# A three-layer interaction network in 32 tiles: ScalarE's roundings, GpSimd's products of layer 0 and one prologue matmul are placed elsewhere

## What was changed

Three of ScalarE's four roundings go from groups 6, 8 and 9 to 11, 12 and 13. GpSimd's product 4 goes from the end of the second pair to the first pair, behind its third addition. For T = 2, which tile 0 prepares, GpSimd makes all seven products, straight from `xa`, and ScalarE's copy and VectorE's four products for T = 2 fall away. One matmul whose result is not used is put between the shift matmuls and layer 0 of tile 0 in the prologue. The other lines fit the counts of the semaphores to this.

```diff
-Z0_POOL_AT = {(1, 4): 4, (2, 0): 5, (3, 0): 6}
+Z0_POOL_AT = {(0, 3): 4, (2, 0): 5, (3, 0): 6}
 FIRST_Z0_POOL_AT = {(0, 2): 4, (0, 3): 5, (0, 4): 6}
+SECOND_Z0_POOL_AT = {(1, 3): (0,), (1, 4): (1, 4), (2, 0): (2, 5), (3, 0): (3, 6)}
 LOW_Z0_AT = {(1, 0): (0, 1), (1, 2): (2,), (1, 3): (3,)}
-HIGH_Z0_AT = {4: 0, 6: 1, 8: 2, 9: 3}
+HIGH_Z0_AT = {4: 0, 11: 1, 12: 2, 13: 3}
 HIGH_W0_AT, LOW_W0_AT = 22, 86
-SECOND_LEFT_AT = 34
-SECOND_Z0_DVE_AT = {130: 0, 136: 1, 142: 2, 148: 3}
...
         def z0_count(e, i):
 
-            return (i - 1) * N_Z0[e] + (K0 if e == DVE else 0) if i > 0 else 0
+            made = [K0, N_Z0[DVE], 0] if e == DVE else [0, N_Z0[POOL], K0]
+            return sum(made[:i]) + max(i - len(made), 0) * N_Z0[e]
...
             def operand0(i, v, q):
 
-                if i == 0 and (v, q) in FIRST_Z0_POOL_AT:
-                    z0_product(1, FIRST_Z0_POOL_AT[v, q])
-                if i + 2 < TILES:
-                    if i + 2 >= SPLIT0_FROM:
-                        for j in LOW_Z0_AT.get((v, q), ()):
-                            z0_low_half(i + 2, j)
+                if i == 0:
+                    if (v, q) in FIRST_Z0_POOL_AT:
+                        z0_product(1, FIRST_Z0_POOL_AT[v, q])
+                    for j in SECOND_Z0_POOL_AT.get((v, q), ()):
+                        z0_product(2, j)
+                elif i + 2 < TILES:
+                    for j in LOW_Z0_AT.get((v, q), ()):
+                        z0_low_half(i + 2, j)
                     if (v, q) in Z0_POOL_AT:
                         z0_product(i + 2, Z0_POOL_AT[v, q])
...
-                    if n == (SECOND_LEFT_AT if first else LEFT_AT) and i + 2 < TILES:
+                    if n == LEFT_AT and SPLIT0_FROM <= i + 2 < TILES:
                         left0(i + 2)
...
-                z0_at = SECOND_Z0_DVE_AT if first else Z0_DVE_AT
...
-                    if n in z0_at and i + 2 < TILES:
-                        z0_product(i + 2, z0_at[n])
+                    if n in Z0_DVE_AT and SPLIT0_FROM <= i + 2 < TILES:
+                        z0_product(i + 2, Z0_DVE_AT[n])
...
-                if i > 0 and j >= SPLIT0:
+                if i == 2:
+                    pe.wait_ge(z0_ready[POOL], z0_count(POOL, 3))
+                elif i > 0 and j >= SPLIT0:
                     pe.wait_ge(z0_ready[POOL], z0_count(POOL, i) + j - SPLIT0 + 1)
...
             for j in range(FIRST_SPLIT):
                 shift_fields(j)
+            keep_busy(1)
             pe.wait_ge(w0_summed, 2)
             for j in range(K0):
                 layer0(0, j)
```

More of the change, by code:

```diff
@@ L502, in left0 @@
                 wait_left(act, i)
-                act.wait_ge(pl_ready[0], i if i < SPLIT0_FROM else i - 1)
+                act.wait_ge(pl_ready[0], max(i - 1, 1))
                 act.wait_ge(z0_ready[DVE], z0_count(DVE, i))
@@ L761, in z0_product @@
             def z0_product(i, j):
-                dve.wait_ge(xa_ready, i)
+                dve.wait_ge(xa_ready, max(i - 1, 1))
                 wait_x0(dve, i)
```

## The computation

```python
def _cin_forward(x, ws, bs):
    b, m, D = x.shape
    prev = x
    logit = []
    for k in range(len(ws)):
        h = prev.shape[1]
        z = jnp.einsum('bmd,bhd->bdmh', x, prev).reshape(b, D, m * h)
        t = jnp.einsum('bdc,co->bdo', z, ws[k]) + bs[k]
        t = jnp.transpose(t, (0, 2, 1))
        norm = jnp.sqrt(jnp.sum(t * t, axis=(-2, -1), keepdims=True))
        t = t / norm
        logit.append(t)
        prev = t
    return jnp.sum(jnp.concatenate(logit, axis=1), axis=-1)
```

## Where the time went without the edit

| | |
|---|---|
| Median of 3 runs | 1986.13 us (1985.9 to 1989.47) |
| Profiled execution | 1987.3 us, span 1985.5 us, mean granted clock 0.997 |
| TensorE matmul busy | 1967.3 us, 99% |
| GpSimd busy | 1781.5 us, 90% |
| VectorE busy | 1735.1 us, 87% |
| ScalarE busy | 1583.8 us, 80% |
| HBM | 68.91 MB read, 35 GB/s over the span |

### Its profile

One profiled execution on the slowest core, in us unless ns is written; L12 is line 12 of the kernel. 1 busy time (PEld: TensorE's weight loads), 2 busy tenths in 40 slices (PEclk: granted clock), 3 DMA queues, 4 the chain that ended last, 5 costly groups with the idle time before them and its releaser, 6 DMA issues. The chain is left out here.

```text
span 1985.5 us, 35163 instructions
## 1 busy us (share of the span) xinstructions
PE 1967.3 (99%) x8654; PEld 1574.8 (79%) x8654; DVE 1735.1 (87%) x5952; ACT 1583.8 (80%) x5403; POOL 1781.5 (90%) x1114
## 2 busy tenths in 40 slices
PE   9999999999999999999999999999999999999997
PEld 5778878877888778788787887788877878878886
DVE  7988899888898888988889988889888899888898
ACT  5878788787887778887878878788877788787786
POOL 5899999999899999999999999989999999999887
PEclk9999999999999999999999999999999999999999
DMA  8222012211122210222101122102212012220000
GB/s 216 42 40 42 12 35 42 43 40 26 20 42 42 41 40 5 43 43 41 41 17 29 43 42 40 32 13 43 42 41 42 8 38 42 41 42 5 4 5 2
DMA packets 57694, 72.73 MB, mean 37 GB/s; under 512 B 18134, under 2 KB 27975, under 8 KB 57491
## 3 DMA queue, kind: packets, MB, share of 16 engines
q1 hardware_dynamic: 56031, 70.04, 16.9%
q10 hardware_dynamic: 1460, 0.46, 0.1%
HBM read 68.91 MB, written 1.57 MB: 35 GB/s over the span
## 5 line engine op out<-in xcount | busy, mean ns | idle before, releaser
L538 ACT ACTIVATE products<-inner,xrow 128x128 f32<-128x128 f32 x4985 | 1419.6, 379 | 356.0 <-PE inner L933 353.5
L751 DVE SCALAR_TENSOR_TENSOR w0t<-inner,xrow,w0t 128x128 f32<-128x128 f32 x4608 | 1301.5, 342 | 168.9 <-PE inner L933 160.5
L931 PE MATMUL inner<-wh,ph 128*128 128x512 f32 (+1 forms) x2560 | 1047.4, 409 | 2.3 <-ACT ph L523 1.3
L409 POOL TENSOR_TENSOR wide<-wide,products 128x1024 f32<-128x1024 f32 x383 | 887.4, 2317 | 125.1 <-ACT products L538 98.5
L933 PE MATMUL inner<-wh,pl 128*128 128x512 f32 (+1 forms) x2560 | 987.9, 386 | 0.0
L932 PE MATMUL inner<-wl,ph 128*128 128x512 f32 (+1 forms) x2560 | 986.5, 385 | 0.0
L931 PEld LDWEIGHTS inner<-wh,ph 128*128 128x128 f32 x2560 | 482.5, 188 | 135.0 <-ACT products L538 20.6
L932 PEld LDWEIGHTS inner<-wl,ph 128*128 128x128 f32 x2560 | 481.8, 188 | 108.2 <-issue 24.1
L933 PEld LDWEIGHTS inner<-wh,pl 128*128 128x128 f32 x2560 | 480.3, 188 | 93.6
L409 POOL TENSOR_TENSOR wide<-products 128x1024 f32<-128x1024 f32 x128 | 307.8, 2405 | 23.7 <-ACT products L538 19.5
L421 POOL TENSOR_TENSOR wide<-wide 128x512 f32<-128x512 f32 x128 | 165.9, 1296 | 7.6
(11 more groups left out here) (58 smaller groups left out, 836.7 us busy)
## 6 DMA issues: line engine op xcount, KB each, us to landing
x<-x SPq DMA_DIRECT2D x62, 546.0 KB
x<-x SPq DMA_DIRECT2D x31, 468.0 KB
xa<-x SPq DMA_DIRECT2D x96, 78.0 KB
xrow<-xr SPq DMA_DIRECT2D x64, 78.0 KB, 3.5
ws<-w SPq DMA_DIRECT2D x8, 512.0 KB, 10.5
out<-outb SPq DMA_DIRECT2D x96, 16.0 KB, 1.4
ws<-w SPq DMA_DIRECT2D x2, 448.0 KB, 12.6
x<-x SPq DMA_DIRECT2D x2, 234.0 KB
```

The lines of the kernel that those rows point to most:

```text
L409: nc.gpsimd.tensor_tensor(wide[:, 0:n], before, product_pair(v, q)[:, 0:n], ALU.add).then_inc(adds, 1)
L538: ins = nc.scalar.activation(products[:, n % PRODUCT_SLOTS, cols], inner[POOL][n % ODD_SLOTS][:, cols], ACT.Copy, scale=xrow[layer - 1][:, ...
L751: ins = nc.vector.scalar_tensor_tensor(to, source, scalar, sum_, ALU.mult, ALU.add)
L931: nc.tensor.matmul(to, ph[k][:, rows], high, start=True, stop=False)
```

## Timing with the edit

New time over old: 0.9935, so faster.

With the change the kernel takes 1974.67 us (median of 4 runs, 1972.78 to 1976.14) against 1986.02 us before; the ratio is 0.9935, 95% interval 0.9923 to 0.9947. It is faster by about 11 us.

The account below looks back on a forecast made before the run. The prediction took TensorE, busy 99% of the span, to bound the kernel. Its terms, 1986.1 - 20 (steady tiles) - 1.7 (prologue) + 1 (tile 0), gave 1965.4; it said 1966 us, range 1960 to 1976.

Parts of the forecast that it names:

- The roundings: Steady tiles, groups 8 and 10: matmuls wait for products delayed by ScalarE's roundings; moving these gains 0.39 us per tile.
- The product: Steady tiles, transposes after the second pair: 0.68 us falls to 0.38 once GpSimd's 1.33 us product moves; gains 0.30 us.
- The fear that the first pair's sum would come late: First pair, every tile: GpSimd's extra product delays transposes up to 0.9 us; with crowded roundings 1992 us; slower: chance 0.03.
- The matmul in the prologue: Gap before layer 0: one matmul keeps the clock up, so 14 passes take 6.0 us, not 7.97; 1.7 us saved.
- The part for T = 2: Tile 0: new waits for GpSimd's sums, 2.3 us and 0.5 us, outweigh VectorE's relief; net loss 1 us.
- VectorE's relief: Tile 0: VectorE loses four products of 0.68 us, and TensorE some 2 us of waits.

## Looking back

### Why the prediction was nearly right, and where it missed

The main cause of the outcome is that TensorE, busy 99% of the span, lost two kinds of small waits in the steady tiles: 0.54 us per tile, 14.6 us over the 27 tiles 2 to 28. The prologue and the first two tiles gave 2.4 us of it back; in all the kernel gained 11.35 us by the medians and 12.7 us between the two profiled executions. Each of the two moves was timed by itself: with only ScalarE's roundings moved the kernel took 0.9958 of before and a tile was shorter by 0.25 us; with only GpSimd's product moved it took 0.9958 as well, and a tile was shorter by 0.27 us. The prediction was 1966 us, the kernel took 1974.67; the direction and the mechanism held. Three terms of the sum had the wrong size: the roundings, the matmul in the prologue, and the part for T = 2.

**The roundings (predicted 0.39 us per tile, found 0.25).** The prediction read that matmuls of groups 8 and 10 start late because ScalarE rounds at groups 6, 8 and 9, and that at groups 11 to 13 ScalarE idles about 1 us per group. Both held: with the roundings there, ScalarE still waits 0.58 us for TensorE before each group's products, and TensorE's weight loads no longer wait for them (20.6 us before). The step that failed is that what one engine gives up is gained in full. TensorE then reached group 10 before VectorE, which has four products, a scaling and a sum between its multiply-adds in that pair, had freed the bank: a new wait of 0.14 us, seen in the trace with the roundings moved alone as in that of the whole change. The profile names no cause for it: with the roundings moved alone it counts 29 more waits of the weight loads, 0.2 us each, as "issue", its word for idle time without a releaser. With VectorE's sum put seven multiply-adds later, on top of the change, this wait was gone, a tile was shorter by another 0.10 us, and the kernel took 0.9911 of before (0.9895 to 0.9928). So the missing part of the gain went to the next engine in the queue.

**The product (predicted 0.30 us per tile, found 0.27).** GpSimd works without a break ahead of the second pair's transposes; the 1.33 us product that stood there went to the first pair, where GpSimd waits for ScalarE's products. The transposes' 0.68 us became 0.38, as forecast. The tile that the prediction read has one of the longest waits: before, the first matmul behind these transposes started 0.36 to 0.44 us after them in the 28 tiles that wait (0.41 on the mean, 0.44 in the tile read) and 0.14 us after them in an unhindered pair, which makes 0.27. The fear that the first pair's sum would come late in turn did not come true: with the product moved alone no new wait appeared.

**The matmul in the prologue (predicted 1.7 us less, found nothing that can be shown).** The prediction took the gap before layer 0 to be what lets the clock fall, and one matmul to be enough to fill it. In the changed kernel layer 0 took 7.97 us, to the hundredth what it took before, and the granted clock was 0.83 in the stretch from 10 to 20 us both times. With the matmul alone the kernel took 0.9999 of before (0.9989 to 1.0008), and in its profiled execution the clock had fallen before the matmul began: its two passes ran at a granted clock of 0.50. What failed is the assumption that the gap has one length: it is set by when the weights land, which differs by more than a microsecond from one execution to the next. The prologue up to the first inner sum took 22.10, 23.93, 24.21 and 24.67 us in four executions without the matmul and 22.42, 24.77 and 25.04 in three with it. Whether the matmul helps on the mean stays open; these seven don't show that it does, and the changed kernel's prologue, 0.8 us longer than before, is one draw of that spread.

**The part for T = 2 (predicted 1 us lost in tile 0, found 1.9 us in tiles 0 and 1).** Giving GpSimd all products for T = 2 puts four more products of 1.3 us ahead of sums that TensorE transposes. The prediction set 2.3 us of new wait at the second pair's transposes and 0.5 at the third's against some 2 us that VectorE's relief would give. With this part alone, the new waits at the transposes are 0.84, 0.90 and 1.11 us behind the second, third and fourth pair: 2.85 us in all, close to the sum forecast, but spread otherwise, and the last one falls in tile 1. What the prediction put at nothing is the norm's matmul of layer 0, which waited 1.76 us for VectorE where it had waited 0.76. The two tiles were longer by 0.9 and 1.0 us, and the part alone took 1.0010 of before (1.0001 to 1.0020), about 2 us: it is a small loss inside a gain. In the changed kernel the same waits are 0.84, 0.89, 1.08 and 1.77 us.

**The sum.** Predicted: 20 us from steady tiles, 1.7 from the prologue, 1 lost in tile 0. Found between the two profiles: 14.6 from 27 steady tiles and 0.5 at the end, 0.7 lost in tile 1, 0.9 lost in tile 0, 0.8 lost in the prologue, 12.7 in all. Of the 8 us that are missing, 4.9 are the steady tiles (20 against 14.6 and the end's 0.5), and the VectorE wait is most of that; 2.5 are the prologue and 0.6 the first two tiles. Every term erred to the same side, so nothing cancelled, and the measured time lies near the slow end of the stated range (1960 to 1976 us).

### What to carry to other kernels

Where the bounding engine is 99% busy, look for its waits in the start times: a matmul whose successor starts 0.38 us on where its siblings start 0.23 us on is a wait that the busy share hides, and thirty tiles multiply it. Move the producer's odd job to a stretch in which the profile shows that producer idle behind the bounding engine. Before booking the whole wait as gain, ask how far behind the next producer is (here VectorE, with four products, a scaling and a sum to make in the same pair): it takes back what is beyond its own slack. And follow a job that is moved ahead of a sum to the end of the chain: the last of the waits that it made stood in the next tile.

### What the runs showed of the hardware that was not expected

The prologue's clock is a matter of the single execution. TensorE's granted clock by stretches of 1 us (busy time and count of each engine, clock, DMA share, GB/s), before and with only ScalarE's roundings moved; the two kernels have the same prologue instruction for instruction. First the kernel before:

```profile
10.00:11.00 1.00, 0.72 (x2) 0.48 (x3) 1.00 (x4) 0.00 (x0) 0.00 (x0) 1.00 1.17 272
11.00:12.00 1.00, 1.00 (x2) 0.34 (x2) 0.42 (x1) 0.00 (x0) 0.00 (x0) 0.59 1.02 223
12.00:13.00 1.00, 1.00 (x2) 0.33 (x1) 0.21 (x1) 0.00 (x0) 0.00 (x0) 0.50 1.03 369
```

and the one with the roundings moved, with its layer 0:

```profile
11.00:12.00 1.00, 1.00 (x3) 0.40 (x3) 0.01 (x1) 0.00 (x0) 0.00 (x0) 1.00 1.09 230
12.00:13.00 1.00, 1.00 (x4) 0.38 (x2) 0.46 (x1) 0.00 (x0) 0.00 (x0) 1.00 1.03 378
...
9.86 6.28 PE L876 MATMUL acc<-x,w0s 117*128 117x512 f32 x14 [0.26 <-DVE w0s L716]
```

Before, TensorE had idled 1.18 us for the weights, and the clock fell from 1.00 to 0.50 (2.4 to 1.2 GHz) a microsecond into layer 0; with the roundings alone the weights were there earlier, TensorE idled 0.26 us, the clock stayed at 1.00 and layer 0 took 6.28 us instead of 7.97. With the whole change and VectorE's sum later, with the unused matmul in front and no idle time, layer 0 took 6.17 us. But the changed kernel lost its clock after 0.87 us of waiting with the same matmul in front, and with the matmul alone the clock fell to 0.50 before that matmul began, so the idle time right ahead of layer 0 is not all that counts. The Trainium skill, page "TensorE: Matmul & The Clock Gate", section "What's actually happening", says that the array's clock has two rates, chosen by how busy TensorE has been lately; the traces agree on the two rates, with 0.50 and 1.00 as the levels here.
